# Sharing the query rotation's last sum between GpSimd and VectorE, with the first queries copied earlier

### What does this kernel compute?

```
q = apply_rope((ln(x) @ Wq.T).reshape(b, t, 16, 64))
k = apply_rope((ln(x) @ Wk.T).reshape(b, t, 16, 64))
v = (ln(x) @ Wv.T).reshape(b, t, 16, 64)
att = softmax(q k^T * 64**-0.5)
x = x + ln((att @ v).reshape(b, t, c) @ Wo.T)
x = x + ln(real(ifft(fft(ln(x)) @ w)) + bias)
```

### What does the change do?

Seven of Q's sixteen tiles (the odd ones but the last) keep their sum on GpSimd; the other nine, the last two among them, get it on VectorE. The two engines use different buffers for the second product. The first three query copies, which stood behind the last sum and the bias load in GpSimd's order, stand ahead of the step of tile 27. Waits count the sums of each engine.

```diff
+    on_gpsimd = lambda r: r >= NT and r % 2 == 1 and r < 2 * NT - 1
+    sums_of = lambda eng, r: sum(1 for k in range(r + 1) if on_gpsimd(k) == (eng == "gpsimd"))
...
         def to_rT(r, U, g):
-            if r < NT:
-                e.wait_ge(v_rope, r + 1)
+            if on_gpsimd(r):
+                e.wait_ge(g_rope, sums_of("gpsimd", r))
             else:
-                e.wait_ge(g_rope, r - NT + 1)
+                e.wait_ge(v_rope, sums_of("vector", r))
...
-        for g in range(NT):
-
-            q = slot(rop, NT + g, NB)
-            e.wait_ge(v_rs, NT + g + 1)
-            e.tensor_tensor(q, q, rsc[g % 2], ALU.add).then_inc(g_rope, 1)
-            e.wait_ge(g_rope, g + 1)
+        for r in range(NT, 2 * NT):
+
+            if r == 2 * NT - 5:
+                q_half(0); q_half(1); q_half(2)
+            if on_gpsimd(r):
+                q = slot(rop, r, NB)
+                e.wait_ge(v_rs, r + 1)
+                e.tensor_tensor(q, q, rsc[1], ALU.add).then_inc(g_rope, 1)
+                e.wait_ge(g_rope, sums_of("gpsimd", r))
         e.dma_start(out=biasb, in_=bias_h[:]).then_inc(d_bias, 16)
...
-        q_half(0); q_half(1); q_half(2)
...
-            second = rsc[0 if r < NT else r % 2]
+            second = rsc[1 if on_gpsimd(r) else 0]
...
-            if r < NT:
+            if not on_gpsimd(r):
                 e.wait_ge(v_rs, r + 1)
                 e.tensor_tensor(out_tile, out_tile, second, ALU.add).then_inc(v_rope, 1)
...
-            if 1 <= r <= NT:
-                e.wait_ge(v_rope, r)
-            elif r >= NT + 2:
-                e.wait_ge(g_rope, r - NT - 1)
+            if on_gpsimd(r) and r >= NT + 2:
+                e.wait_ge(g_rope, sums_of("gpsimd", r) - 1)
+            elif not on_gpsimd(r) and r >= 1:
+                e.wait_ge(v_rope, sums_of("vector", r) - 1)
...
             if hc == 0:
-                e.wait_ge(g_rope, NT)
+                e.wait_ge(v_rope, sums_of("vector", 2 * NT - 1))
```

### Where does the old version spend its time?

How to read it: one execution, slowest core, us unless ns; L and a number is a source line. 1 busy time by engine, 2 the same in 40 slices (tenths; PEclk the granted TensorE clock), 3 DMA queues, 4 the chain that set the end, 5 groups by cost and what they waited for, 6 DMA issues and landing times.

```text
span 848.6 us, 12790 instructions; the slowest of 8 cores (844.7 to 848.6 us)
## 1 busy us (share of the span) xinstructions
PE 805.8 (95%) x3769; PEld 346.3 (41%) x3769; DVE 505.2 (60%) x463; ACT 585.8 (69%) x608; POOL 284.4 (34%) x391
## 2 busy tenths in 40 slices
PE   0899999996999999999999999999999999999996
PEld 0455443442444344334444444444444443444442
DVE  3353679974333356556666675675665576665675
ACT  3254000001998799899888988989898898988744
POOL 3244247466620022622222333223233222342233
PEclk9999999998999999999999999999999999999998
DMA  9684897744300000160301011110102011011122
GB/s 206 143 166 102 123 194 169 135 90 111 125 1 1 1 1 1 51 100 3 74 26 37 26 38 51 38 38 25 39 26 63 25 38 38 25 39 46 42 75 100
DMA packets 61015, 55.81 MB, mean 66 GB/s; under 512 B 48019, under 2 KB 50196, under 8 KB 59924
## 3 DMA queue, kind: packets, MB, share of 16 engines
q1 hardware_dynamic: 54240, 40.41, 18.3%
q0 software_dynamic: 5552, 8.78, 7.1%
q10 hardware_dynamic: 1158, 5.80, 2.3%
HBM read 43.85 MB, written 8.39 MB: 62 GB/s over the span
## 4 chain that ended last, share of the span: by engine, by line
PE 85%; DVE 7%; DMA 4%; issue 1%; ACT 1%; POOL 1%; DVEq 0%; POOLq 0%; ACTq 0%; SPq 0%
PE psA L686 28%; PE psB L705 26%; PE psB L617 8%; PE psB L751 6%; PE psA L617 5%; PE psB L725 5%; PE psB L527 4%; DMA W<-wvt 3%; DMA U<-hr 2%; DVE hr L860 2%; DVE hr L864 2%; DVE rec L861 1%; PE psB L755 1%; PE psA L634 1%; PE psB L529 1%
## 5 line engine op out<-in xcount | busy, mean ns | idle before, releaser
L1089 ACT ACTIVATE xs<-psA 128x1024 bf16<-128x1024 f32 x512 | 515.4, 1024 | 185.6 <-PE psA L686 172.1
L914 DVE RECIPROCAL rec<-psB 64x512 f32<-64x512 f32 x63 | 211.4, 3355 | 184.1 <-PE psB L705 183.2
L686 PE MATMUL psA<-hr,U 128*128 128x512 bf16 x1024 | 306.9, 382 | 9.2 <-POOL hr L379 7.3
L705 PE MATMUL psB<-xs,U 128*128 128x512 bf16 x1024 | 305.6, 380 | 0.0
L705 PEld LDWEIGHTS psB<-xs,U 128*128 128x128 bf16 x1024 | 100.1, 98 | 122.5 <-issue 3.3
L686 PEld LDWEIGHTS psA<-hr,U 128*128 128x128 bf16 x1024 | 89.8, 97 | 146.7 <-issue 63.1
L330 POOL TENSOR_SCALAR vv<-mv 128x1 f32<-128x1 f32 x60 | 13.5, 225 | 326.5 <-DVE mv L845 325.9
L617 PE MATMUL psB<-W,U 128*128 128x512 bf16 x432 | 98.2, 384 | 0.4 <-DVE rec L861 0.4
L617 PE MATMUL psA<-W,U 128*128 128x512 bf16 x336 | 75.1, 379 | 1.7 <-DVE rec L861 1.5
L379 POOL COPY hr<-U 64x512 bf16<-64x512 bf16 x64 | 38.8, 607 | 78.3 <-PE psA L686 69.9
L725 PE MATMUL psB<-W 128*128 128x512 bf16 x192 | 64.9, 379 | 0.0
(11 more groups left out here) (151 smaller groups left out, 618.6 us busy)
## 6 DMA issues: line engine op xcount, KB each, us to landing
xs<-x SPq DMA_DIRECT2D x32, 512.0 KB, 4.5
out<-x1g SPq DMA_DIRECT2D x15, 512.0 KB, 2.7
xs<-wrm ACTq DMA_DIRECT2D x3, 1024.0 KB, 5.8
W<-wvt POOLq DMA_DIRECT2D x2, 1024.0 KB, 25.0
W<-wkpt POOLq DMA_DIRECT2D x1, 2048.0 KB, 26.5
W<-wqpt POOLq DMA_DIRECT2D x1, 2048.0 KB, 20.6
xs<-wim ACTq DMA_DIRECT2D x2, 1024.0 KB, 7.8
hr<-wim SPq DMA_DIRECT2D x2, 1024.0 KB, 4.9
```

The lines of the kernel that those rows point to most:

```text
L686: ins = e.matmul(ps[:, 512 * k:512 * k + 512], U1[:, T * (h // 2) + 128 * kt:T * (h // 2) + 128 * kt + 128], qz[:, QG * (hc % NB):QG * (hc ...
L705: ins = e.matmul(pv, U2[:, o:o + 128], PT[:, 1024 * (i % NB) + 512 * k:1024 * (i % NB) + 512 * k + 512], start=(kt == 0), stop=(kt == NT - 1))
L914: e.reciprocal(rec[o:o + 64, :], pv[l:l + 64, :]).then_inc(v_rc, 1)
L1089: e.activation(slot(PT, i, NB), pss_of(i), AF.Exp, scale=0.125).then_inc(a_exp, 1)
```

### How fast was the old version?

| | |
|---|---|
| median of 3 runs (range) | 850.38 us (850.33 to 851.59) |
| profiled execution | 850.45 us |
| its span, slowest of the cores | 848.6 us (844.7 to 848.6) |
| busy PE / DVE / ACT / POOL | 95% / 60% / 69% / 34% |
| PE in the chain that ended last | 85% |
| 200 to 205 us: PE, DVE, POOL busy | 0.45, 2.35, 3.66 us |
| 205 to 210 us: PE busy, granted clock | 1.86 us, 0.57 |
| 210 to 215 us: PE busy, granted clock | 4.87 us, 0.75 |
| 215 to 220 us: PE busy, granted clock | 5.00 us, 1.00 |

### What happened to the run time?

Change in run time: -1.1%.

The changed kernel takes 840.87 us (median of 4 runs, 840.40 to 841.56) against 850.36 us for the kernel before, measured beside it (4 runs). The ratio is 0.9888, with a 95% interval of 0.9873 to 0.9903: 1.1% faster, 9.5 us. Some executions of any of these kernels are slower, with a lower granted clock on the cores of one die: the ratios and intervals leave them out, the medians of all runs count them. In the profiled execution the slowest core, core 7 in both kernels, spans 839.4 us after 848.6; the mean over the eight cores falls from 846.0 to 836.9 us.

The account below looks back on a forecast made before the run. TensorE was taken as the limit, before and after. From last projection to first FFN-matrix product, 15.3 us would become an estimated 6.4, 8.9 us less; predicted time 841.5 us, range 839.5 to 845.0.

Parts of the forecast that it names:

- The place: Between TensorE's last query projection and first scores: the 7.35 us pause released by GpSimd's copy goes; other waits are over by 200.5 us.
- The sum: From last query projection to first FFN-matrix product: 15.3 us before, an estimated 6.4 us after, 8.9 us less.
- 1.3 us of waiting for the first exponential: At TensorE's first scores: the only wait left after the projections, about 1.3 us, counted in the 6.4 us.
- four rounds of 1.03 us: Before the first FFN-matrix product: four rounds at full clock, 1.03 us each, counted in the 6.4 us.
- The clock: First scores after the pause: clock granted at 0.57 and 0.75, so four matmuls take 1.86 us.
- nine more sums would not make VectorE the limit: Query projections: VectorE takes nine sums of 0.69 us, one per pair, idling 2.2 us per pair before; TensorE stays the limit.
- the sums would rarely meet GpSimd at work: VectorE's sums: GpSimd's 2.1 us pass during VectorE's 2.4 us of next-tile products; a sum meeting busy GpSimd took 2.79 us.
- What falls due behind it: Behind the earlier first FFN-matrix product: nothing, neither the folds nor the sine table, falls due before it is ready.
- The feared case: Query projections: every VectorE sum meets GpSimd, 2.79 us each; pairs cost 7.8 us against 6.9; near 852 us; slower 0.03.

### Why was the prediction right?

The main cause of the measured 9.5 us: in the kernel before, TensorE had finished the last query projection and stood still for 7.35 us, because the copies of the first heads' queries, for which everything was long there, came in GpSimd's order behind its last rotation sum. That sum waits for the products of the last projected tile, so the copies could never be done by the end of the projections. In the changed kernel the pause is absent, and the first product for the FFN's matrix starts 8.97 us earlier.

- **The place.** The prediction took the pause ahead of the first scores for the whole gain and found that nothing else held the scores back. So it was: they follow the projections at once, and on the slowest core 8.97 of the 9.2 us of the span were won between the projections and that first product. With the copies moved alone the kernel took 841.41 us and with the sums shared alone 841.66 us, against 849.03 us for the kernel before beside them. Sharing the sums with the last one left on GpSimd, so that the copies stood behind it again, gave 850.18 us. The change therefore does one thing twice; the prediction told the moved copies as the mechanism and did not see that the shared sums would do nearly all of it alone, with the first copy done 0.34 us before the projections end and a pause of 0.48 us left.
- **The sum.** The prediction priced the stretch from the end of the projections to the first FFN product at 15.3 us before and, by an estimate, 6.4 after. Measured after: from the last projection's end, at 193.35 + 7.07 = 200.42 us, to 206.81 us, which is 6.4 us. That it agrees so closely is partly luck: the prediction counted 1.3 us of waiting for the first exponential and four rounds of 1.03 us (4.1 us), and the trace has 0.89 us of waiting and, from 202.18 to 206.81 us, five rounds of scores and values in 4.63 us. The shares on this core: 207.80 - 200.26 = 7.54 us by the earlier first score, and 7.98 - 6.55 = 1.43 us by the clock in the rounds behind it.
- **The clock.** The prediction counted the slow first scores as part of the loss, and the trace of the kernel before shows them. Windows of one microsecond on core 7 of that kernel (us, busy time of PE, PEld, DVE, ACT, POOL; then PEclk, the granted clock, DMA share, GB/s):

```profile
204.00:205.00 1.00, 0.00 (x0) 0.00 (x0) 0.00 (x0) 0.00 (x0) 1.00 (x1) 1.00 1.02 171
205.00:206.00 1.00, 0.00 (x0) 0.00 (x0) 0.00 (x0) 0.00 (x0) 0.45 (x2) 0.83 0.95 348
206.00:207.00 1.00, 0.00 (x0) 0.00 (x0) 0.00 (x0) 0.00 (x0) 1.00 (x2) 0.50 0.60 161
...
211.00:212.00 1.00, 1.00 (x4) 0.38 (x3) 0.00 (x0) 0.76 (x1) 0.86 (x2) 0.50 0.95 377
212.00:213.00 1.00, 1.00 (x4) 0.34 (x3) 0.00 (x0) 0.43 (x2) 1.00 (x1) 0.76 0.93 393
213.00:214.00 1.00, 1.00 (x5) 0.32 (x4) 0.00 (x0) 1.00 (x2) 1.00 (x2) 1.00 0.36 148
```

- **VectorE.** The prediction held that nine more sums would not make VectorE the limit, since a pair of tiles gets only one sum (the last pair gets two, and its second sum began at 203.28 us, after the projections). Measured: 5.33 us for a pair with one sum on VectorE against 6.91 us on TensorE, and TensorE's waits for the products went from 1.9 to 2.4 us only. It also held that the sums would rarely meet GpSimd at work: seven of nine took 0.69 us, one met the copies (1.12 us) and the last a fold (1.60 us). The Trainium skill, "SBUF — State Buffer", section "Who interferes with whom", says that a VectorE instruction with two inputs in SBUF contends with a GpSimd instruction that reads SBUF, and that the order in which they are issued decides which of them is blocked. Both long sums began while GpSimd was working, which agrees; that the overlap made them long is not shown, since no run here took it away by itself.
- **What falls due behind it.** The prediction held that the weights' folds and the sine table would still be in time. GpSimd did get a new wait of 5.82 us for a block of weights, but in the changed kernel TensorE waits for no fold and not for the sine table.

The feared case, every sum of VectorE held up by GpSimd and a time near 852 us, did not come up: it needed 2.79 us for a sum, and only two of nine went over 0.69 us.

### What carries over to other kernels?

An engine that works in program order can hold up the critical path with work whose inputs were ready long ago; look at what stands directly ahead of the operation that releases a pause, and ask what that waits for. Two remedies for one pause can be the same one, as here, where moving three copies or moving the late sum to another engine (with eight others) each gave most of the gain; count such a gain once. The pause of TensorE had a second price behind it here, the slow rounds until the clock was back (1.43 us on the slowest core behind a pause of 7.35), and it is read from the stretch behind the pause, in windows fine enough to show the two levels.

### What did the runs show of the hardware?

How long the clock stayed low after the same pause differed between the cores of one execution. In the kernel before, the stretch from the first score to the first FFN product took 213.06 - 204.18 = 8.88 us on core 0, 213.38 - 205.36 = 8.02 us on core 2 and 211.91 - 204.52 = 7.39 us on core 5, after pauses of 7.35 to 7.38 us. At full clock it took 6.54 to 6.55 us on these cores in the changed kernel. So the same pause cost between 0.85 and 2.33 us behind it. The granted clock of core 5 reads 1.00 from 208 us on, 3.5 us after its first score, and that of core 0 from 211 us on, 6.8 us after its first score. The kernel's time is that of its slowest core, and these traces don't tell which of these prices it pays.

The clock also fell where TensorE did not pause. Later in both kernels comes a string of matmuls with a single output column each, from 264.75 to 267.33 us on core 7 of the changed kernel, with TensorE busy throughout. Windows of the changed kernel on core 7, in the columns of the windows above:

```profile
265.00:266.00 1.00, 1.00 (x20) 0.88 (x20) 0.00 (x0) 0.66 (x1) 0.00 (x0) 1.00 0.00 0
...
267.00:268.00 1.00, 1.00 (x10) 0.55 (x9) 0.00 (x0) 0.00 (x0) 0.00 (x0) 0.50 0.00 0
...
271.00:272.00 1.00, 1.00 (x5) 0.28 (x4) 0.00 (x0) 0.61 (x2) 0.00 (x0) 1.00 0.00 0
```

The two score matmuls behind the string take 1.04 us, where two take 0.59 us at the full clock. The clock fell at this string on five of the eight cores of the kernel before and on six of the changed one; on the others it stayed at 1.00. So TensorE can be busy and lose its clock, and this loss is not what the change removed.
